# The distance projection turned by four mirrors so that a tile multiplies 192 columns where it multiplied 196, and the last addition of a unit moved to GpSimd

## The chip, the cores and the metric

One Trainium2 chip, all 8 cores. The cores run the same program on different output channels and exchange nothing. A time is device microseconds (us) of the slowest core for one execution. The kernel before takes 1245.63 us, the median of three runs (1245.14, 1245.63, 1249.95).

## The reference, cut to what matters

The input x is 32 images of 256 channels, 56x56 pixels, fp32.

```
y  = relu(batchnorm(depthwise_conv3x3(x)))          # statistics over all images and pixels
q  = proj_w @ y + proj_b                            # 256 channels to D=64, per pixel
dist[e] = |q|^2 + |p_e|^2 - 2 q.p_e                 # distance to E=4 prototypes p_e of 64 numbers
weights = softmax(-|gamma| * dist)                  # over the 4 prototypes
mixed   = sum_e weights[e] * (expert_w[e] @ y)      # 4 experts, 256 to 256 channels each
out     = relu(batchnorm(mixed) + x)
```

Written with z = proj_w @ y and c_e = p_e - proj_b, the distance is |z|^2 - 2 z.c_e + |c_e|^2. A rotation or reflection of the 64-dimensional space, applied to both proj_w and the c_e, changes neither |z|^2 nor z.c_e.

## The kernel before, in words

Each core owns 32 of the 256 output channels, but needs y for all channels, so every core computes the whole first convolution.

**First stage** (0 to about 650 us). The 256 channels are done as 128 pairs. A pair is loaded into one of four slots (`X_SLOTS`), ScalarE (`copy_below`, L638) and VectorE (`copy_beside`, L763) each build a part of the halo from it, TensorE convolves it (L512, eight fp32 matmuls of 392 columns), ScalarE copies the result from PSUM to one of three stage slots (L662), VectorE takes its statistics (L803, L807), GpSimd keeps the last 224 columns (L610) and issues the small corner loads (L333, L340, L341), and SyncE stores the rest to DRAM and issues the load of pair p+4 once pair p is convolved. VectorE's iteration p is: `copy_beside(p+2)`, wait for the copy of pair p, four statistics, their aggregation. At p = 16 `prepare()` computes small constants. The program of each engine is written out by hand; the engines meet in semaphores alone.

**Between the stages.** TensorE folds the prototypes into four extra weight columns (`linear`, L524) and sums |c_e|^2 (L526), VectorE copies these (L831, L832) and computes the batch norm's scale and shift, which ScalarE needs for y.

**Second stage** (about 655 to 1190 us). The 100352 pixels are 784 tiles of 128, taken in 99 units: 2 tiles, 6 tiles, and then 8 tiles each. y of a unit has three slots. For a unit u of 8 tiles:

- ScalarE makes y of the unit in two activations, one for each half of the channels (`make_y`, L681).
- TensorE multiplies each tile with both halves of `weights` (L544): 128 expert columns (4 experts x 32 channels), 64 projection columns, 4 linear columns, 196 in all. The stationary operand is y, the moving one the weights. Each matmul is two records in the trace, so a unit of 8 tiles is 32 records. PSUM holds two units.
- ScalarE squares the 64 projection columns (L692).
- VectorE adds the constant to the four linear columns (L863), sums the squares (L865), adds, takes the smallest, subtracts (L867 to L869).
- ScalarE takes the exponential (L695).
- VectorE sums, inverts, forms the gates (L874 to L876), multiplies the 128 expert columns of each tile by them (L877), adds experts 0,1 to 2,3 (L881), and adds the two that are left into `mixture` (L882). In idle time between these it takes statistics of finished mixture (`measure`, L851).

ScalarE's program in this stage sets the order of the work around the change:

```
for u in range(UNITS):
    if u + 1 < UNITS:
        make_y(u + 1)
    act.wait_ge(unit_done, u + 1)
    ... Square(u)        # L692
    act.wait_ge(beyond_ready, u + 1)
    ... Exp(u)           # L695
```

So y of unit u+2 is made behind Exp(u), and Exp(u) waits for VectorE's L863 to L869 of unit u. SyncE loads the convolution of unit u+3 when unit u is done, beside which it writes the kept columns back to DRAM (units 4 to about 36, `flush`) and loads parts of x for the residual.

**Third stage** (about 1190 to 1250 us). VectorE finishes the statistics of `mixture` (L851, L887), the second batch norm follows, and x is added, on TensorE for seven of 16 pieces and on VectorE and GpSimd for nine.

## Time and profile before

| | us |
|---|---|
| median of three runs | 1245.63 |
| the profiled execution: its own time | 1257.23 |
| its span, slowest core (0) | 1255.3 |
| spans of the eight cores | 1242.0 to 1255.3 |
| TensorE busy | 1022.4 (81%) |
| VectorE busy | 996.8 (79%) |
| ScalarE busy | 853.1 (68%) |
| GpSimd busy | 509.1 (41%) |

The profile's page gives the chain that ended last as 49% TensorE, 35% DMA, 7% ScalarE, 4% VectorE: transfers in the first stage, L544 in the second. The engine names in the rows are PE for TensorE (PEld its weight loads), DVE for VectorE, ACT for ScalarE, POOL for GpSimd, SPq for transfers issued by SyncE. A busy share is an average over stages with different limits, so the stages are read one by one, and within a stage the idle time in front of an instruction and what ended it says more than the share.

### The profile page before, as it was taken

Reading aid. Unit: us, or ns where it says so; the run is one execution under the profiler, and the core shown is the slowest. Engines: PE = TensorE matmul, PEld = TensorE weight load, DVE = VectorE, ACT = ScalarE, POOL = GpSimd, SP = SyncE. Lnnn points to the kernel's source line nnn. Section 1 sums busy time; section 2 is a strip of 40 time slices with the busy share of each in tenths; the row PEclk is TensorE's granted clock in tenths of the full one; section 3 lists DMA queues with packets and bytes.
Section 4 is the critical chain, followed back from the end, with each engine's and each line's share of the span. In section 5 each row is a group of like instructions: output and inputs, shape, how many; then the busy total and the mean of one; then the engine's idle time right before and its main releaser. Section 6 shows DMA issues by size and latency. Waiting matters only on the chain.

```text
span 1255.3 us, 17842 instructions; the slowest of 8 cores (1242.0 to 1255.3 us)
## 1 busy us (share of the span) xinstructions
PE 1022.4 (81%) x6404; PEld 751.3 (60%) x6404; DVE 996.8 (79%) x2055; ACT 853.1 (68%) x757; POOL 509.1 (41%) x655
## 2 busy tenths in 40 slices
PE   7776766767667667766669999999999999999877
PEld 4322322323223223322239899999999999999834
DVE  8767787787877777777776777888988888989996
ACT  5877787787878787887765555656555555666435
POOL 8765777687768677777720000000000000000065
PEclk9988898888889898899989999999999999999979
DMA  8989999999999999999976989896666666666457
GB/s 246 314 286 301 319 324 311 312 323 327 327 314 315 303 329 316 301 320 329 321 251 218 268 266 287 281 287 240 228 221 223 219 222 222 224 226 227 156 208 300
DMA packets 114030, 345.54 MB, mean 275 GB/s; under 512 B 39176, under 2 KB 58920, under 8 KB 105752
## 3 DMA queue, kind: packets, MB, share of 16 engines
q1 hardware_dynamic: 97704, 338.65, 80.4%
q0 software_dynamic: 16128, 5.70, 2.7%
q8 instruction: 51, 0.84, 0.3%
q14 instruction: 35, 0.29, 0.1%
q10 hardware_dynamic: 112, 0.07, 0.0%
HBM read 228.56 MB, written 115.61 MB: 274 GB/s over the span
## 4 chain that ended last, share of the span: by engine, by line
PE 49%; DMA 35%; ACT 7%; DVE 4%; issue 2%; POOL 1%; SPq 1%; ACTq 0%; DVEq 0%; POOLq 0%
PE psum L544 36%; DMA taps_x_kept_then_mixture<-in_x 23%; PE psum L512 10%; DMA conv_scratch<-n_conv_then_y_then_x_own 5%; ACT taps_x_kept_then_mixture L638 5%; DMA n_conv_then_y_then_x_own<-conv_scratch 3%; DMA taps_x_kept_then_mixture<-in_x_last_col 3%; ACT n_conv_then_y_then_x_own L662 1%; PE psum L564 1%; PE psum L576 1%; POOL taps_x_kept_then_mixture L333 1%; DVE taps_x_kept_then_mixture L877 1%; DMA taps_x_kept_then_mixture<-conv_scratch 1%; ACT n_conv_then_y_then_x_own L681 0%; DVE stats L851 0%
## 5 line engine op out<-in xcount | busy, mean ns | idle before, releaser
L512 PE MATMUL psum<-taps_x_kept_then_mixture 128*64 128x392 f32 x2048 | 425.8, 565 | 198.0 <-ACT taps_x_kept_then_mixture L638 161.6
L544 PE MATMUL psum<-xperts_projection_linear,n_conv_then_y_then_x_own 128*128 128x196 f32 x3072 | 511.5, 329 | 3.4 <-ACT n_conv_then_y_then_x_own L681 3.2
L544 PEld LDWEIGHTS psum<-xperts_projection_linear,n_conv_then_y_then_x_own 128*128 128x128 f32 x3072 | 509.2, 190 | 5.6 <-ACT n_conv_then_y_then_x_own L681 5.5
L512 PEld LDWEIGHTS psum<-taps_x_kept_then_mixture 128*64 128x64 f32 x2048 | 181.3, 154 | 402.7 <-issue 390.6
L638 ACT ACTIVATE taps_x_kept_then_mixture<-taps_x_kept_then_mixture 16x2688 f32<-16x2688 f32 x128 | 312.3, 2440 | 114.7 <-DMA taps_x_kept_then_mixture<-in_x 114.1
L763 DVE COPY taps_x_kept_then_mixture<-taps_x_kept_then_mixture 32x2688 f32<-32x2688 f32 x128 | 202.0, 1579 | 138.2 <-DMA taps_x_kept_then_mixture<-in_x 137.6
L803 DVE BATCH_NORM_STATS2 ept_and_stats_then_x_own<-n_conv_then_y_then_x_own 128x6 f32<-128x392 f32 x512 | 252.3, 556 | 5.7 <-ACT n_conv_then_y_then_x_own L662 1.8
L621 POOL TENSOR_TENSOR ept_and_stats_then_x_own<-ept_and_stats_then_x_own,affine 128x1568 f32<-128x1568 f32 (+2 forms) x5 | 14.1, 2851 | 554.8 <-DVE shift_rest L904 554.8
L681 ACT ACTIVATE n_conv_then_y_then_x_own<-n_conv_then_y_then_x_own,affine 128x1024 f32<-128x1024 f32 x192 | 226.7, 1228 | 6.7 <-DMA n_conv_then_y_then_x_own<-conv_scratch 6.7
L333 POOL DMA_DIRECT2D taps_x_kept_then_mixture<-in_x x252 | 229.6, 916 | 2.0 <-DVE taps_x_kept_then_mixture L772 1.7
L662 ACT ACTIVATE n_conv_then_y_then_x_own<-psum 128x1568 f32<-128x1568 f32 x128 | 187.0, 1461 | 19.4 <-PE psum L512 12.0
L695 ACT ACTIVATE exps<-distance_beyond_nearest,gamma_signs 128x32 f32<-128x32 f32 (+1 forms) x99 | 31.8, 321 | 156.0 <-DVE distance_beyond_nearest L869 156.0
L877 DVE TENSOR_TENSOR taps_x_kept_then_mixture<-psum,gates 128x1024 f32<-128x1024 f32 (+1 forms) x99 | 120.1, 1214 | 3.4
L692 ACT ACTIVATE taps_x_kept_then_mixture<-psum 128x512 f32<-128x512 f32 (+1 forms) x99 | 58.6, 592 | 53.9 <-PE psum L544 53.9
L610 POOL COPY taps_x_kept_then_mixture<-n_conv_then_y_then_x_own 128x224 f32<-128x224 f32 x87 | 45.1, 518 | 120.2 <-ACT n_conv_then_y_then_x_own L662 119.9
L340 POOL DMA_DIRECT2D taps_x_kept_then_mixture<-in_x_last_row x126 | 88.8, 705 | 0.0
L341 POOL DMA_DIRECT2D taps_x_kept_then_mixture<-in_x_last_col x126 | 87.0, 691 | 0.0
L881 DVE TENSOR_TENSOR taps_x_kept_then_mixture<-taps_x_kept_then_mixture 128x512 f32<-128x512 f32 (+1 forms) x99 | 67.7, 684 | 2.9
L865 DVE TENSOR_REDUCE q_norm<-taps_x_kept_then_mixture 128x8 f32<-128x512 f32 (+1 forms) x99 | 66.4, 670 | 0.0
L863 DVE TENSOR_TENSOR distances<-psum,constant_of_distance 128x32 f32<-128x32 f32 (+1 forms) x99 | 19.0, 191 | 44.0 <-ACT taps_x_kept_then_mixture L692 42.8
L882 DVE TENSOR_TENSOR taps_x_kept_then_mixture<-taps_x_kept_then_mixture 128x256 f32<-128x256 f32 (+1 forms) x99 | 41.8, 422 | 3.4
L807 DVE BATCH_NORM_AGGREGATE mean_var_by_position<-ept_and_stats_then_x_own 128x2 f32<-128x24 f32 x128 | 33.8, 264 | 4.4
(123 smaller groups left out, 489.0 us busy)
## 6 DMA issues: line engine op xcount, KB each, us to landing
taps_x_kept_then_mixture<-in_x SPq DMA_DIRECT2D x128, 784.0 KB, 13.5
conv_scratch<-n_conv_then_y_then_x_own SPq DMA_DIRECT2D x128, 672.0 KB, 12.6
n_conv_then_y_then_x_own<-conv_scratch SPq DMA_DIRECT2D x82, 1024.0 KB, 6.5
n_conv_then_y_then_x_own<-conv_of_last_columns SPq DMA_DIRECT2D x14, 1024.0 KB, 5.2
out<-taps_x_kept_then_mixture SPq DMA_DIRECT2D x15, 784.0 KB, 3.8
...
ept_and_stats_then_x_own<-in_x_own SPq DMA_DIRECT2D x7, 784.0 KB, 6.6
...
```

The costliest lines, as they stand in the source:

```text
L333: queue.dma_start(x_rows[CORNER_AT:QUAD:CORNER_STEP, s, h * GRID:(h + 1) * GRID - 1, 0:GRID_ROW - N], x[p, CORNER_FROM:len(TOP), h].rearra ...
L340: queue.dma_start(x_ring[CORNER_LAST_ROW, s, :, DOWN:COLS - N], x_last_row[p, across - 2:across, :, N:]).then_inc(landed[s], 16)
L341: queue.dma_start(x_rows[CORNER_LAST_COL, s, :, GRID_ROW - N:], x_last_col[p, SIDE:]).then_inc(landed[s], 16)
L512: done = nc.tensor.matmul(psum[p % 2][h * POS:(h + 1) * POS, j * BANK:j * BANK + SUB], taps_at[:, block % 2, 2 * (p % BLOCK_PAIRS) + h, :] ...
L544: done = nc.tensor.matmul(unit_psum(u)[:, t, 0:COLUMNS], y_of(u)[:, g, t * P:(t + 1) * P], weights[:, g, :], start=g == 0, stop=g == G - 1)
L638: nc.scalar.activation(x_ring[BELOW_AT:BELOW_AT + len(TOP), p % X_SLOTS, :, 0:DOWN], x_ring[BASE_AT:BASE_AT + len(TOP), p % X_SLOTS, :, GR ...
L662: nc.scalar.activation(stage[:, p % STAGE_SLOTS].rearrange("p (j q) -> p j q", q=SUB), psum[p % 2][:, :].rearrange("p (j q) -> p j q", q=B ...
L681: nc.scalar.activation(here, here, ACT.Relu, bias=aff1[:, 1, g:g + 1], scale=aff1[:, 0, g:g + 1]).then_inc(y_ready, 1)
L763: nc.vector.tensor_copy(x_rows[BESIDE_AT:P, s, :, 0:GRID_ROW - N], x_rows[BASE_AT:BASE_AT + QUAD, s, :, N:]).then_inc(beside_copied, 1)
L803: done = nc.vector.bn_stats(st1[:, p % STAGE_SLOTS, 6 * j:6 * (j + 1)], stage[:, p % STAGE_SLOTS, j * SUB:(j + 1) * SUB])
L877: nc.vector.tensor_tensor(prod[:, 0:n], here[:, :, 0:EXPERT_COLS].rearrange("p t (e o) -> p t e o", e=E), gates[:, 0:n].unsqueeze(3).broad ...
L881: step(nc.vector.tensor_tensor(prod[:, 0:n, 0:E // 2], prod[:, 0:n, 0:E // 2], prod[:, 0:n, E // 2:], ALU.add))
```

## The change

The weights lose the four linear columns. In the first stage, VectorE, TensorE and ScalarE compute four Householder mirrors, one for each prototype, that turn the space so that prototype k has components only along the first k+1 axes. `find_mirror(k)` is done at pairs 24, 40, 56 and 72 (a small sum on TensorE, a square root on ScalarE, some 20 small VectorE instructions), `apply_mirror(k)` at pairs 32, 48, 64 and 80 (a matmul of 260 columns and one VectorE instruction). Between the stages TensorE transposes the turned projection rows into `weights` and spreads the 4x4 component table. In the second stage the four scalar products come from the first four projection columns: VectorE multiplies them by the table (128 numbers per partition and unit) and sums fives of them, the fifth being the constant (160 numbers). The last addition of a unit goes to GpSimd; VectorE waits for it one unit later, and once at the end. The separate load of the transposed projection is dropped.

```diff
-COLUMNS = EXPERT_COLS + D + E
+COLUMNS = EXPERT_COLS + D
+SUM_AT = [24, 40, 56, 72]
+APPLY_AT = [p + 8 for p in SUM_AT]
...
     # TensorE, first stage, ahead of the convolution of pair p
+                if p in SUM_AT:
+                    k = SUM_AT.index(p)
+                    pe.wait_ge(turn_sum_ready, k + 1)
+                    nc.tensor.matmul(psum[p % 2][0:D, 0:2], ones[:, 0:D], to_sum[:, :], start=True, stop=True).then_inc(turn_summed, 1)
+                    pe.wait_ge(turn_sum_read, k + 1)
+                if p in APPLY_AT:
+                    k = APPLY_AT.index(p)
+                    pe.wait_ge(mirror_ready, k + 1)
+                    nc.tensor.matmul(psum[p % 2][0:D, 0:E + C], mirror_repeated, to_turn[:, :], start=True, stop=True).then_inc(mirrored, 1)
+                    pe.wait_ge(turn_applied, k + 1)
...
     # GpSimd, second stage
+            for u in range(UNITS):
+                n = TILES_OF[u]
+                pool.wait_ge(halves_added, u + 1)
+                nc.gpsimd.tensor_tensor(mixture[:, TILE_FROM[u]:TILE_FROM[u + 1], :], prod[:, 0:n, 0], prod[:, 0:n, 1], ALU.add
+                                        ).then_inc(mixed_ready, 1)
...
     # ScalarE, first stage, behind the copy of pair p and ahead of copy_below(p + AHEAD)
+                if p + 1 in SUM_AT:
+                    act.wait_ge(turn_norm_ready, SUM_AT.index(p + 1) + 1)
+                    nc.scalar.activation(root[:, :], norm[:, :], ACT.Sqrt).then_inc(turn_root_ready, 1)
...
     # VectorE, first stage, at the end of iteration p
+                if p + 2 in SUM_AT:
+                    find_mirror(SUM_AT.index(p + 2))
+                if p + 2 in APPLY_AT:
+                    apply_mirror(APPLY_AT.index(p + 2))
+                if p == APPLY_AT[-1]:
+                    split_turned()
...
     # VectorE, second stage, unit u
                 dve.wait_ge(squared, u + 1)
-                nc.vector.tensor_tensor(dist[:, 0:n], here[:, :, EXPERT_COLS + D:COLUMNS],
-                                        constant[:, :].unsqueeze(1).broadcast_to([P, n, E]), ALU.add)
+                nc.vector.tensor_tensor(parts[:, 0:n, :, 0:E], here[:, :, EXPERT_COLS:EXPERT_COLS + E].unsqueeze(2).broadcast_to([P, n, E, E]),
+                                        turn[:, :, :].unsqueeze(1).broadcast_to([P, n, E, E]), ALU.mult).then_inc(parts_ready, 1)
+                dve.wait_ge(parts_ready, u + 1)
+                nc.vector.tensor_reduce(out=dist[:, 0:n], in_=parts[:, 0:n], axis=AX.X, op=ALU.add)
                 nc.vector.tensor_reduce(out=q_norm[:, 0:n], in_=squares[:, 0:n], axis=AX.X, op=ALU.add).then_inc(summed_q, 1)
...
+                if u >= 1:
+                    dve.wait_ge(mixed_ready, u)
                 measure(1)
...
-                step(nc.vector.tensor_tensor(prod[:, 0:n, 0:E // 2], prod[:, 0:n, 0:E // 2], prod[:, 0:n, E // 2:], ALU.add))
-                step(nc.vector.tensor_tensor(mixture[:, TILE_FROM[u]:TILE_FROM[u + 1], :], prod[:, 0:n, 0], prod[:, 0:n, 1], ALU.add))
+                nc.vector.tensor_tensor(prod[:, 0:n, 0:E // 2], prod[:, 0:n, 0:E // 2], prod[:, 0:n, E // 2:], ALU.add).then_inc(halves_added, 1)
             assert not to_measure
+            dve.wait_ge(mixed_ready, UNITS)
```

The new VectorE helpers of the first stage, `step(x)` being "issue x and wait for its end":

```diff
+            def find_mirror(k):
+                pivot, column = ident[0:D, k:k + 1], from_bias[:, k:k + 1]
+                dve.wait_ge(ident_ready, 1)
+                step(nc.vector.tensor_tensor(below_pivot[:, :], column, tail[:, :], ALU.mult))
+                nc.vector.tensor_tensor(to_sum[:, 0:1], below_pivot[:, :], below_pivot[:, :], ALU.mult)
+                nc.vector.tensor_tensor(to_sum[:, 1:2], column, pivot, ALU.mult).then_inc(turn_sum_ready, 1)
+                dve.wait_ge(turn_summed, k + 1)
+                nc.vector.tensor_copy(summed_rows[:, :], psum[SUM_AT[k] % 2][0:D, 0:2]).then_inc(turn_sum_read, 1)
+                dve.wait_ge(turn_sum_read, k + 1)
+                nc.vector.tensor_scalar(norm[:, :], summed_rows[:, 0:1], LEAST, None, ALU.max).then_inc(turn_norm_ready, 1)
...
+                dve.wait_ge(turn_root_ready, k + 1)
...
+                nc.vector.tensor_copy(mirror_repeated, mirror[:, :].broadcast_to([D, D])).then_inc(mirror_ready, 1)
+                step(nc.vector.tensor_tensor(tail[:, :], tail[:, :], pivot, ALU.subtract))
+            def apply_mirror(k):
+                dve.wait_ge(mirrored, k + 1)
+                nc.vector.scalar_tensor_tensor(to_turn[:, :], psum[APPLY_AT[k] % 2][0:D, 0:E + C], scaled_mirror[:, 0:1], to_turn[:, :],
+                                               ALU.mult, ALU.add).then_inc(turn_applied, 1)
+                dve.wait_ge(turn_applied, k + 1)
```

Between the stages the two fold matmuls of 4 columns become two transposes of 64 columns, one matmul of 16 columns comes beside the one of 4, and VectorE's copies grow from 8 and 4 numbers to 128, 16 and 4, with one more that writes the constant beside the parts.

## Rows read from the trace of the kernel before

**Rows 1.** Engine busy time by stretch, slowest core (PE, PEld, DVE, ACT, POOL, PEclk, DMA share, GB/s)

```profile
200.00:300.00 100.00, 71.38 (x476) 30.91 (x474) 76.67 (x123) 79.48 (x51) 73.57 (x102) 0.86 0.99 318
...
700.00:800.00 100.00, 97.82 (x584) 96.71 (x585) 77.30 (x200) 58.40 (x74) 0.00 (x0) 1.00 0.88 272
...
1000.00:1100.00 100.00, 100.00 (x605) 100.00 (x605) 88.46 (x226) 59.68 (x76) 0.00 (x0) 1.00 0.63 221
```

**Rows 2.** Timeline of one unit in the second stage: start, us, engine, line; idle before

```profile
1001.17 0.60 ACT L692 ACTIVATE taps_x_kept_then_mixture<-psum 128x512 f32<-128x512 f32 x1 [0.53 <-PE psum L544]
1001.87 0.19 DVE L863 TENSOR_TENSOR distances<-psum,constant_of_distance 128x32 f32<-128x32 f32 x1 [0.37 <-ACT taps_x_kept_then_mixture L692]
1001.98 0.68 DVE L865 TENSOR_REDUCE q_norm<-taps_x_kept_then_mixture 128x8 f32<-128x512 f32 x1
...
1003.36 0.32 ACT L695 ACTIVATE exps<-distance_beyond_nearest,gamma_signs 128x32 f32<-128x32 f32 x1 [1.59 <-DVE distance_beyond_nearest L869]
1003.59 2.36 ACT L681 ACTIVATE n_conv_then_y_then_x_own<-n_conv_then_y_then_x_own,affine 128x1024 f32<-128x1024 f32 x2
...
1004.40 1.22 DVE L877 TENSOR_TENSOR taps_x_kept_then_mixture<-psum,gates 128x1024 f32<-128x1024 f32 x1
1005.66 0.69 DVE L881 TENSOR_TENSOR taps_x_kept_then_mixture<-taps_x_kept_then_mixture 128x512 f32<-128x512 f32 x1
1006.38 0.42 DVE L882 TENSOR_TENSOR taps_x_kept_then_mixture<-taps_x_kept_then_mixture 128x256 f32<-128x256 f32 x1
1006.48 0.60 ACT L692 ACTIVATE taps_x_kept_then_mixture<-psum 128x512 f32<-128x512 f32 x1 [0.53 <-PE psum L544]
```

**Rows 3.** Timeline where TensorE had waited for y: ScalarE and TensorE, 715 to 724 us

```profile
715.06 2.37 ACT L681 ACTIVATE n_conv_then_y_then_x_own<-n_conv_then_y_then_x_own,affine 128x1024 f32<-128x1024 f32 x2 [1.52 <-DMA n_conv_then_y_then_x_own<-conv_scratch]
...
723.10 0.60 ACT L692 ACTIVATE taps_x_kept_then_mixture<-psum 128x512 f32<-128x512 f32 x1 [0.45 <-PE psum L544]
...
717.49 12.71 PE L544 MATMUL psum<-xperts_projection_linear,n_conv_then_y_then_x_own 128*128 128x196 f32 x75 [1.18 <-ACT n_conv_then_y_then_x_own L681]
```

**Rows 4.** Chain of waits: start, us, engine, line; matmuls of second and third stage

```profile
820.32 340.03 PE psum L544 x2048
...
1218.80 2.64 PE psum L564 x8
```

**Rows 5.** Timeline: VectorE instructions with 128 numbers per partition

```profile
651.31 0.29 DVE L813 TENSOR_TENSOR off_mean<-mean_var_by_position,psum 128x128 f32<-128x128 f32 x1 [0.58 <-PE psum L531]
...
660.80 0.28 DVE L865 TENSOR_REDUCE q_norm<-taps_x_kept_then_mixture 128x2 f32<-128x128 f32 x1
```

**Rows 6.** Groups of GpSimd instructions by shape: busy us, mean ns, idle before

```profile
L621 POOL TENSOR_TENSOR ept_and_stats_then_x_own<-ept_and_stats_then_x_own,affine 128x768 f32<-128x768 f32 x1 | 1.8, 1817 | 554.8 <-DVE shift_rest L904 554.8
```

**Rows 7.** Timeline, third stage: VectorE beside a running GpSimd addition

```profile
1203.62 10.61 POOL L621 TENSOR_TENSOR ept_and_stats_then_x_own<-ept_and_stats_then_x_own,affine 128x768 f32<-128x768 f32 x4 [554.83 <-DVE shift_rest L904]
...
1206.13 0.96 DVE L917 TENSOR_TENSOR taps_x_kept_then_mixture<-psum,ept_and_stats_then_x_own 128x768 f32<-128x768 f32 x1
```

**Rows 8.** Timeline, first stage, around the start of one pair on TensorE

```profile
574.21 1.55 DVE L763 COPY taps_x_kept_then_mixture<-taps_x_kept_then_mixture 32x2688 f32<-32x2688 f32 x1 [1.33 <-DMA taps_x_kept_then_mixture<-in_x]
...
576.75 2.85 PE L512 MATMUL psum<-taps_x_kept_then_mixture 128*64 128x392 f32 x16 [2.07 <-ACT taps_x_kept_then_mixture L638]
577.80 0.27 DVE L807 BATCH_NORM_AGGREGATE mean_var_by_position<-ept_and_stats_then_x_own 128x2 f32<-128x24 f32 x1
```

**Rows 9.** Timeline: a small VectorE instruction, and a small matmul with its reader

```profile
653.63 0.16 DVE L822 TENSOR_TENSOR newton<-inverse 128x2 f32<-128x2 f32 x1
...
1198.06 0.64 PE L550 MATMUL psum<-mean_var,mean_of_all_everywhere 128*128 128x32 f32 x2 [11.19 <-DVE mean_var L887]
...
1198.80 0.19 DVE L813 TENSOR_TENSOR off_mean<-mean_var,psum 128x32 f32<-128x32 f32 x1 [0.80 <-PE psum L550]
```

**Rows 10.** The page's DMA issues: count, KB each, median us to landing

```profile
taps_x_kept_then_mixture<-in_x SPq DMA_DIRECT2D x128, 784.0 KB, 13.5
```

**Rows 11.** Timeline: start of the second stage on ScalarE

```profile
655.50 1.09 ACT L681 ACTIVATE taps_x_kept_then_mixture<-taps_x_kept_then_mixture,affine 128x256 f32<-128x256 f32 x2 [2.10 <-DMA taps_x_kept_then_mixture<-conv_scratch]
```

79 lines of the change are left out of this document (56 added, 23 removed).

## The prediction

> **What bounds the kernel now.** I read the busy time by stretch first [rows 1]. In the first stage (200 to 300 us) the 16 DMA engines are busy 0.99 of the time and no compute engine over 0.80: transfers bound it. Late in the second stage (1000 to 1100 us) TensorE is busy 100.00 of 100 us at full granted clock with DMA at 0.63; at 700 to 800 us it is 97.82, with DMA at 0.88. The chain of waits agrees: 340.03 us of L544 without another engine [rows 4]. It holds 2048 records, 32 to a unit, so 64 units at 5.31 us; the squares of two units start at 1001.17 and 1006.48, again 5.31 [rows 2].
>
> That looks like room for 2% of this stage. But the share does not say how far behind TensorE the others are. So I read one unit as a loop [rows 2]. The square of unit u starts at 1001.17. ScalarE then sits idle 1.59 us until VectorE's L863 to L869 are through, takes the exponential, and makes y of unit u+2 from 1003.59 to 1005.95. It is idle 0.53 us again until unit u+1 is done. y of unit u+2 thus hangs on the square of unit u, which hangs on TensorE's end of unit u: a loop through all three engines that spans two units of TensorE. Its length can be read where TensorE did wait [rows 3]: y was ready at 715.06 + 2.37 = 717.43 and TensorE began at 717.49, 0.06 later (I use 0.05, the ends being rounded). The next square came at 723.10, 5.61 after that start: 5.31 of work and 0.30 of hand-over (first weight load, which is hidden otherwise, and the semaphore to ScalarE). The loop is 4.78 (square to y ready, 1005.95 - 1001.17) + 0.05 + 5.31 + 0.30 = 10.44 us for two units. TensorE alone needs 10.62. So the loop has 0.18 us to spare in two units, and this is what the change has to fit in.
>
> **TensorE's columns.** 16 matmuls of 196 columns take 5.31 us, 332 ns each. In the third stage four matmuls of 416, 384, 384 and 384 columns take 2.64 us [rows 4]: 1.68 ns a column against 1.69 here, so cost goes with columns. 192 columns make 5.31 x 192/196 = 5.20 us a unit, 0.11 less. Over 98 units' worth of tiles (784 / 8) that is 10.6 us if nothing else bound. Bounds of the unit: 5.20 and 5.31.
>
> **VectorE ahead of the exponential.** Out goes L863 on 32 numbers, which cost 0.11 from its start to the next start, since L865 overlaps it [rows 2]. In come a multiplication of 128 numbers, 0.29 by an instruction of that size that reads PSUM [rows 5]; a wait for it, 0.03 by the gap between L881 and L882 (5.66 + 0.69 to 6.38) [rows 2]; and a sum over 160 numbers. A sum of 128 takes 0.28 [rows 5] and of 512 takes 0.68 [rows 2], so 160 takes 0.31; the sum of squares behind it again overlaps it by 0.08. New: 0.29 + 0.03 + 0.31 - 0.08 = 0.55, less 0.11 = 0.44 us more in front of the exponential. Bounds: 0.30, if each of the two overlapped fully into its neighbour but for its growth, and 0.55, if 32 short groups cost the sum more than 8 long ones. I take 0.44, as both ends of each interpolation are close.
>
> **The sum for the second stage.** The loop becomes 10.44 + 0.44 - 0.11 = 10.77, or 5.39 a unit, while TensorE alone would need 5.20. The loop takes over and the unit gets 0.08 us longer, not 0.11 shorter. ScalarE by itself (square, wait, exponential, y; back to back) has 4.78 - 0.09 + 0.44 = 5.13 and does not bind. VectorE by itself: out goes L882 with its gap, 0.42 + 0.03, in come 0.44, so its unit stays at the 4.93 of L863's start to L882's end (1001.87 to 1006.80), plus up to 0.3 where statistics are squeezed in; it fits 5.39. From about unit 30 on, 68 units x 0.08 = 5.4 us. The first thirty are partly held up by loads (97.82 of 100 us [rows 1]; the 1.52 us that ScalarE waited for a DMA [rows 3]). Such waits shrink when the unit gets longer, as the load then has more time: I take 0.5 us for these units, bounds -1.2 and 2.4. The stage: +5.9 us. With the bounds of 0.30 and 0.55 it is -0.5 and +11.
>
> **GpSimd's addition.** It reads 256 numbers twice. 768 took 1.82 us [rows 6], so 0.61 in proportion, with a fixed part more; I take 0.7, bounds 0.61 and 1.82. It starts when L881 ends, about 0.3 us behind the next square's start, and VectorE asks for it only when the exponential is released, 2.2 + 0.4 us behind that square. So the wait costs nothing in the loop, and would at a GpSimd instruction of over 2.2 us. Queued behind this wait are only `measure` and the gates, which come after the exponential. At the end it shows: in place of L882 (0.03 + 0.42 + 0.04 to the statistics) comes a hand-over of 0.1 as from ScalarE to VectorE (1001.77 to 1001.87) [rows 2], 0.7, and 0.1 back, 0.4 us more. The last unit's longer chain adds 0.44. Third stage: +0.85 us, bounds 0.7 and 2.
>
> **The mirrors in the first stage.** At the trace's pair that starts on TensorE at 576.75, VectorE's iteration two pairs earlier ends at 578.07 [rows 8]. At pairs 24, 40, 56 and 72 TensorE needs three small instructions from behind that point, 0.2 each with their gaps (0.16 by itself [rows 9]), then a small matmul and its copy, 0.74 from start to reader [rows 9] and 0.2: it starts near 579.7, 2.9 us late. VectorE goes on with about 14 small instructions (2.8 us) and a root on ScalarE (0.3, and 1.3 the first time if a table is loaded), before `copy_beside` of the next pair, 1.55 [rows 8], so that the next pair is some 4.4 us late; it gains back about 1 us a pair. The four applications make a pair 1.9 us late each. If all of it came through: 4 x 4.4 + 4 x 1.9 = 25 us. What hides it is the transfer queue: a load of 784 KB lands 13.5 us after its issue [rows 10], over two and a half pairs of 5 us, so the engines have work in front of a load that is issued 4 us late, and DMA is what bounds. Without that cover the 25 stand. I take 1.0, bounds -0.2 (the dropped load) and 8.
>
> **Between the stages** VectorE copies 148 numbers in place of 12 and writes 32 more, about 0.5 us, of which TensorE's answer covers 0.58 [rows 5]; beyond it ScalarE waits 2.10 us for a load of the first unit [rows 11]. Cost 0; if neither covered, 0.5.
>
> **Sum.** 5.9 + 0.85 + 1.0 = 7.75 us. Against the profiled execution's own 1257.23 (span 1255.3) this gives 1265.0 (span 1263.0). That execution lies 0.9% over the median of the runs shown, but its second stage runs at full clock with the same unit, so I put the same sum on the median: 1245.63 + 7.7 = 1253.3 us.
>
> **Rivals.**
> - A, TensorE stays the bound in the second stage and the columns come through: -10.6 + 0.85 + 1.0 = -8.75, 1236.9 us, faster. For it: 100.00 busy. Against it: with 5.20 in it the loop is 10.33 + x for an added work x, and TensorE's two units are 10.40, so x must be under 0.07 us; from there on half of what is over it comes on each unit. Two instructions can hardly do that. The Trainium skill (Perfetto Trace Analysis, "Identifying the Most-Contended Engine") says to find the engine of highest occupancy and to optimise it first; by that rule this change is right and the time comes out as in A. Chance 0.10.
> - B, the loop binds but the new work is nearer 0.3 us (break-even is 0.28, where loop/2 is 5.31), or ScalarE's part has more room than I read: stage -1 to +2, total 0 to +4, 1247.5 us. Chance 0.17.
> - C, the mirrors come through for a third or more: +8 or more there, 1261 us or above. For it: DMA at 0.99 has nothing to spare, and pairs already differ. Against it: the 13.5 us in the queue. Chance 0.08.
> - D, GpSimd's addition slows VectorE. If the multiplication waited for its end, about 0.4 us more in the loop, 0.2 a unit, 20 us: 1273. Against it: VectorE's L917 took 0.96 for 768 numbers while GpSimd was adding [rows 7], in line with 0.69 for 512 and 1.22 for 1024 [rows 2]. Chance 0.04. The Trainium skill (SBUF — State Buffer, "SBUF: two separate sides") says that a VectorE instruction with two inputs in SBUF and a GpSimd instruction that reads SBUF lock each other out. The multiplication has one input in PSUM and the sums have one input, so by that rule too the loop is left alone; L867, which has two, comes 1 us after the addition's end.
>
> **How the numbers follow.** The forecast has 0.61, its own range 1248.5 to 1258. What a measurement of this kernel tells from no change is 0.5%, 6.2 us: 1239.4 and 1251.9. Of the forecast's 0.61 about 0.15 lie under 1251.9, so same is 0.15 + 0.17 = 0.32; faster is A's 0.10; slower the rest, 0.46 + 0.08 + 0.04 = 0.58. The range of 8 in 10 leaves out A, D and the upper half of C: 1244 to 1261.
>
> **What would show it.** Right: squares 5.39 us apart at 1000 to 1100 us and TensorE no longer 100% busy there, with short waits for ScalarE's L681 in front of L544 in nearly all units; ScalarE's idle time ahead of the exponential up from 1.59 to about 2.03, ahead of the square down from 0.53 to about 0.17; the matmul record down from 329 to about 322 ns; the multiplication near 0.29 and the sum near 0.31. In the first stage pairs 24, 40, 56 and 72 late on TensorE by 3 to 4 us while the stage's end moves by 1. Wrong: squares 5.20 apart (A), under 5.34 (B), a first stage over 4 us longer (C), VectorE's new instructions longer than interpolated (D).

## The result and the profile after

The kernel after takes 1249.38 us against 1245.43 for the kernel before (medians of 20 runs each); the ratio is 1.0031, 95% interval 1.0018 to 1.0044, so 3.9 us slower, 2.2 to 5.5 by the interval. The forecast was 1253.3, 7.7 us slower. The direction is right and so is the loop that the forecast rests on, as the runs below show; the size is about twice the measured one. A change of 3.9 us also lies inside the band (1239.4 to 1251.9) that the prediction counted as no change, with a chance of 0.32 against 0.58 for slower; 20 runs of each kernel resolve less than that band.

Busy time of the engines by stretch, kernel after, slowest core (its columns are those of [rows 1]):

```profile
200.00:300.00 100.00, 68.30 (x472) 29.43 (x470) 80.91 (x160) 78.48 (x51) 71.14 (x100) 0.90 0.98 323
700.00:800.00 100.00, 94.96 (x565) 91.14 (x564) 75.38 (x193) 57.33 (x71) 12.74 (x18) 1.00 0.89 266
1000.00:1100.00 100.00, 99.75 (x599) 96.58 (x598) 87.67 (x221) 60.21 (x76) 13.15 (x19) 1.00 0.65 222
```

At 1000 to 1100 us the matmuls are at 99.75 where they were at 100.00, which looks like nothing. The column behind it says more: weight loads are at 96.58, where they were at 100.00. The count says it best: 599 matmul records in 100 us, where there were 605. TensorE has fewer columns to do in each and gets through fewer of them.

Timeline of a unit, kernel after, to be laid beside [rows 2]:

```profile
1003.22 0.60 ACT L726 ACTIVATE taps_x_kept_then_mixture<-psum 128x512 f32<-128x512 f32 x1 [0.33 <-PE psum L569]
1003.44 0.72 POOL L644 TENSOR_TENSOR taps_x_kept_then_mixture<-taps_x_kept_then_mixture 128x256 f32<-128x256 f32 x1 [4.49 <-DVE taps_x_kept_then_mixture L969]
1003.85 0.29 DVE L947 TENSOR_TENSOR parts_of_distance<-psum,nent_weights_of_distance 128x128 f32<-128x128 f32 x1 [0.49 <-ACT taps_x_kept_then_mixture L726]
1004.18 0.32 DVE L950 TENSOR_REDUCE distances<-parts_of_distance 128x32 f32<-128x160 f32 x1
1004.41 0.68 DVE L951 TENSOR_REDUCE q_norm<-taps_x_kept_then_mixture 128x8 f32<-128x512 f32 x1
...
1005.79 0.32 ACT L729 ACTIVATE exps<-distance_beyond_nearest,gamma_signs 128x32 f32<-128x32 f32 x1 [1.98 <-DVE distance_beyond_nearest L955]
1006.02 2.36 ACT L715 ACTIVATE n_conv_then_y_then_x_own<-n_conv_then_y_then_x_own,affine 128x1024 f32<-128x1024 f32 x2
...
1008.45 0.60 ACT L726 ACTIVATE taps_x_kept_then_mixture<-psum 128x512 f32<-128x512 f32 x1
...
1013.94 0.60 ACT L726 ACTIVATE taps_x_kept_then_mixture<-psum 128x512 f32<-128x512 f32 x1 [0.33 <-PE psum L569]
```

The squares start at 1003.22, 1008.45 and 1013.94: 5.23 and 5.49 us apart in turn, 5.36 in the mean, where they were all 5.31 apart. A pattern that repeats every two units is what a loop over two units can leave; TensorE's own work is the same in every unit. The multiplication takes 0.29, the sum 0.32, GpSimd's addition 0.72. ScalarE waits 1.98 us for the exponential, 0.39 more than the 1.59 of [rows 2]. ScalarE idles 0.33 us ahead of one square and not at all ahead of the next, 0.17 in the mean, the figure that was forecast.

What waited for what, kernel after, 700 to 1170 us (us in total, times, longest):

```profile
ACT exps L729 <- DVE distance_beyond_nearest L955: 170.1, 86, 2.0
PEld psum L569 <- ACT n_conv_then_y_then_x_own L715: 20.3, 48, 1.8
ACT taps_x_kept_then_mixture L726 <- PE psum L569: 13.8, 39, 0.5
PE psum L569 <- ACT n_conv_then_y_then_x_own L715: 4.7, 9, 1.5
```

TensorE's weight loads, whose stationary operand is y, waited for y 48 times in 87 units: in about every second one, where the prediction had named nearly all. The matmul row alone shows 9 such waits, as the matmul ahead of the gap is recorded as still running (a record runs 0.16 us into the next); whoever reads just that row does not see the new bound.

For the other numbers I took the start of every square of units 2 to 98 on all eight cores of each profile. "Unit" is the mean distance from unit 32 to unit 98, "first thirty" that from 2 to 32, "end" is from the last square to the end of the span. The experiments were run in three groups, each beside the kernel before, whose median was 1255.9 (e1 to e4), 1245.9 (e5 to e8) and 1252.1 us (e9 to e11), so ratios are compared and not times.

| kernel | ratio to before, 95% | unit, us | first thirty | units 2 to 98, us | end, us |
|---|---|---|---|---|---|
| before | 1 | 5.32 | 5.42 | 513.6 | 68.5 |
| after | 1.0031 (1.0018 to 1.0044) | 5.36 | 5.44 | 517.1 | 69.3 |
| e1, 196 columns | 1.0078 (1.0059 to 1.0098) | 5.42 | 5.44 | 520.5 | 69.2 |
| e2, no mirrors | 1.0040 (1.0024 to 1.0057) | 5.37 | 5.39 | 515.7 | 69.2 |
| e3, before + GpSimd's addition | 0.9991 (0.9965 to 1.0017) | 5.32 | 5.44 | 513.9 | 68.8 |
| e4, before + three adds | 1.0309 (1.0275 to 1.0343) | 5.75 | 5.65 | 549.0 | 69.9 |
| e5, after + second wait | 1.0048 (1.0028 to 1.0068) | 5.40 | 5.48 | 520.4 | 69.3 |
| e6, e3 + three adds | 1.0167 (1.0092 to 1.0241) | 5.53 | 5.55 | 531.0 | 69.4 |
| e7, after, half of y early | 1.0058 (1.0030 to 1.0085) | 5.35 | 5.52 | 518.8 | 69.1 |
| e8, before, half of y early | 1.0068 (1.0045 to 1.0090) | 5.40 | 5.55 | 523.1 | 68.4 |
| e9, after, halves in turn | 0.9952 (0.9932 to 0.9973) | 5.25 | 5.33 | 506.2 | 69.2 |
| e10, before, halves in turn | 0.9986 (0.9966 to 1.0006) | 5.31 | 5.32 | 510.0 | 68.6 |
| e11, e3 + one add | 1.0004 (0.9984 to 1.0023) | 5.32 | 5.42 | 513.3 | 68.9 |

Units 2 to 98 give +3.5 us and the end +0.8, together 4.3; the measured 3.9 has an interval of 2.2 to 5.5, so these two are the whole of it as far as the runs resolve. (The 5.32 of before holds a few units that still wait for loads; the others are at 5.31.) The ends of the first stage lie 10 us and more apart between cores and between executions of the same kernel, so one profile says nothing on a microsecond there; the ratios have to.

### The profile page after: what moved, and what is told of

Its sections match the earlier page's. It is cut to its first block, busy times and chain, and to the rows that moved or that the text cites. A ratio compares the mean times of both kernels' runs of the same rounds, so it can differ in the third digit from the quotient of the medians.

```text
span 1249.1 us, 18030 instructions; the slowest of 8 cores (1230.1 to 1249.1 us)
## 1 busy us (share of the span) xinstructions
PE 1016.0 (81%) x6422; PEld 733.7 (59%) x6422; DVE 1008.3 (81%) x2143; ACT 852.7 (68%) x761; POOL 577.7 (46%) x754
## 4 chain that ended last, share of the span: by engine, by line
PE 46%; DMA 36%; ACT 6%; DVE 4%; SPq 3%; issue 2%; POOL 2%; ACTq 0%; POOLq 0%; DVEq 0%
PE psum L569 34%; DMA taps_x_kept_then_mixture<-in_x 24%; PE psum L535 8%; DMA n_conv_then_y_then_x_own<-conv_scratch 6%; ACT taps_x_kept_then_mixture L669 3%; DMA taps_x_kept_then_mixture<-in_x_last_col 3%; DMA conv_scratch<-n_conv_then_y_then_x_own 2%; PE psum L589 1%; PE psum L601 1%; ACT n_conv_then_y_then_x_own L715 1%; POOL taps_x_kept_then_mixture L349 1%; SPq L362 1%; ACT n_conv_then_y_then_x_own L693 1%; SPq L419 1%; DVE taps_x_kept_then_mixture L797 1%
## 5 line engine op out<-in xcount | busy, mean ns | idle before, releaser
L535 PE MATMUL psum<-taps_x_kept_then_mixture 128*64 128x392 f32 x2048 | 413.6, 552 | 176.3 <-ACT taps_x_kept_then_mixture L669 139.8
L569 PE MATMUL psum<-experts_projection,n_conv_then_y_then_x_own 128*128 128x192 f32 x3072 | 514.3, 328 | 7.9 <-ACT n_conv_then_y_then_x_own L715 6.4
L569 PEld LDWEIGHTS psum<-experts_projection,n_conv_then_y_then_x_own 128*128 128x128 f32 x3072 | 496.8, 190 | 25.2 <-ACT n_conv_then_y_then_x_own L715 23.5
L535 PEld LDWEIGHTS psum<-taps_x_kept_then_mixture 128*64 128x64 f32 x2048 | 175.3, 150 | 371.2 <-issue 357.1
L644 POOL TENSOR_TENSOR taps_x_kept_then_mixture<-taps_x_kept_then_mixture 128x256 f32<-128x256 f32 (+1 forms) x99 | 71.3, 720 | 478.5 <-DVE taps_x_kept_then_mixture L969 478.5
L349 POOL DMA_DIRECT2D taps_x_kept_then_mixture<-in_x x252 | 235.2, 938 | 2.0 <-DVE taps_x_kept_then_mixture L806 1.7
L965 DVE TENSOR_TENSOR taps_x_kept_then_mixture<-psum,gates 128x1024 f32<-128x1024 f32 (+1 forms) x99 | 120.1, 1214 | 3.4
L357 POOL DMA_DIRECT2D taps_x_kept_then_mixture<-in_x_last_col x126 | 80.2, 636 | 0.0
L947 DVE TENSOR_TENSOR parts_of_distance<-psum,nent_weights_of_distance 128x128 f32<-128x128 f32 (+1 forms) x99 | 28.8, 291 | 46.3 <-ACT taps_x_kept_then_mixture L726 46.1
L962 DVE TENSOR_REDUCE exp_total<-exps 128x8 f32<-128x32 f32 (+1 forms) x99 | 17.8, 180 | 25.1 <-ACT exps L729 25.1
L882 DVE BATCH_NORM_AGGREGATE mean_var_by_position<-ept_and_stats_then_x_own 128x2 f32<-128x24 f32 x128 | 33.8, 264 | 4.4
```

Of the source, the lines that this page charges most:

```text
L349: queue.dma_start(x_rows[CORNER_AT:QUAD:CORNER_STEP, s, h * GRID:(h + 1) * GRID - 1, 0:GRID_ROW - N], x[p, CORNER_FROM:len(TOP), h].rearra ...
L357: queue.dma_start(x_rows[CORNER_LAST_COL, s, :, GRID_ROW - N:], x_last_col[p, SIDE:]).then_inc(landed[s], 16)
L535: done = nc.tensor.matmul(psum[p % 2][h * POS:(h + 1) * POS, j * BANK:j * BANK + SUB], taps_at[:, block % 2, 2 * (p % BLOCK_PAIRS) + h, :] ...
L569: done = nc.tensor.matmul(unit_psum(u)[:, t, 0:COLUMNS], y_of(u)[:, g, t * P:(t + 1) * P], weights[:, g, :], start=g == 0, stop=g == G - 1)
L644: nc.gpsimd.tensor_tensor(mixture[:, TILE_FROM[u]:TILE_FROM[u + 1], :], prod[:, 0:n, 0], prod[:, 0:n, 1], ALU.add).then_inc(mixed_ready, 1)
L965: nc.vector.tensor_tensor(prod[:, 0:n], here[:, :, 0:EXPERT_COLS].rearrange("p t (e o) -> p t e o", e=E), gates[:, 0:n].unsqueeze(3).broad ...
```

## The experiments

**e1: TensorE's columns put back.**

```diff
-COLUMNS = EXPERT_COLS + D
+COLUMNS = EXPERT_COLS + D + E        # the last four are zeros and not read
```

The four columns are set to zero once, in the first stage. TensorE has 196 columns again, and nothing else in the second stage changes.

> The kernel after, but each tile again multiplies 196 columns (four columns of zeros behind the projection). My theory, that a loop over two units (square of unit u, VectorE up to the exponential, y of unit u+2, TensorE's unit u+2) bounds the second stage after the change: the loop of 10.72 us gets 0.11 longer, so a unit goes from 5.36 to 5.41 us, half of TensorE's 0.11; time 3.5 to 5 us above the kernel after (ratio to before about 1.007). Rival, TensorE bounds and something else costs the gain: the full 0.11 comes back, 10.5 us above the kernel after (ratio 1.0115), a unit at 5.47 us. If nothing of it shows (ratio 1.003), TensorE has nothing to do with the bound.

Timeline, e1, ScalarE:

```profile
1000.74 0.60 ACT L726 ACTIVATE taps_x_kept_then_mixture<-psum 128x512 f32<-128x512 f32 x1 [0.16 <-PE psum L569]
...
1006.24 0.60 ACT L726 ACTIVATE taps_x_kept_then_mixture<-psum 128x512 f32<-128x512 f32 x1 [0.34 <-PE psum L569]
...
1011.56 0.60 ACT L726 ACTIVATE taps_x_kept_then_mixture<-psum 128x512 f32<-128x512 f32 x1 [0.16 <-PE psum L569]
```

The squares are 5.50 and 5.32 us apart in turn, 5.41 in the mean; the kernel after has 5.36. TensorE's 0.11 us weighs 0.05, half, as in a loop of two units in which it stands once. Units 2 to 98 are 3.4 us longer than in the kernel after. By the ratios 1.0078 - 1.0031 is 5.9 us, 3 to 9 by the two intervals: above the expected 3.5 to 5, though not clear of it, and clear of the rival's 10.5.

**e2: the mirrors left out.** `find_mirror`, `apply_mirror`, the sums, matmuls and roots of the first stage are not run; the second stage's instructions are the same. The kernel leaves out the turning, so its gates are those of another distance.

> The kernel after with the four mirrors of the first stage left out (no sums, no roots, no applications; the projection stays as it is, so the gates are those of another distance); the second stage runs the same instructions. My theory: the transfers that wait in the queue hide all of the mirrors, the time is that of the kernel after within 1 us (ratio to before about 1.003) and the second stage is unchanged at 5.36 us a unit. Rival, the mirrors come through: the time falls by 4 to 8 us, to or under the kernel before.

Ratio 1.0040 beside 1.0031 of the kernel after: nothing comes back when the mirrors go. The unit is 5.37 beside 5.36. By the two intervals the mirrors cost at most 1.5 us, so a cost of 4 us or more is excluded and one of 1 us isn't. What they do to single pairs is in the trace. Timeline, kernel after, around pair 24, the first mirror:

```profile
136.41 0.26 DVE L882 BATCH_NORM_AGGREGATE mean_var_by_position<-ept_and_stats_then_x_own 128x2 f32<-128x24 f32 x1
136.59 0.09 DVE L836 TENSOR_TENSOR rows_from_pivot<-bias_and_projection_rows,from_pivot_on 64x1 f32<-64x1 f32 x1
...
137.28 0.24 PE L526 MATMUL psum<-square_and_pivot,ones 64*64 64x2 f32 x2 [3.81 <-DVE square_and_pivot L838]
137.56 0.15 DVE L840 COPY norm_and_pivot<-psum 64x2 f32<-64x2 f32 x1 [0.43 <-PE psum L526]
...
137.76 7.14 PE L535 MATMUL psum<-taps_x_kept_then_mixture 128*64 128x392 f32 x32 [0.24 <-DVE norm_and_pivot L840]
...
140.03 0.14 DVE L858 TENSOR_TENSOR from_pivot_on<-from_pivot_on,identity 64x1 f32<-64x1 f32 x1
140.21 1.55 DVE L797 COPY taps_x_kept_then_mixture<-taps_x_kept_then_mixture 32x2688 f32<-32x2688 f32 x1
```

TensorE stood 3.81 us in front of the small sum, and VectorE spent 136.59 to 140.17 on the mirror, 3.6 us, before it could build the next pair's halo. The 3.81 is not the lateness, since TensorE idles ahead of most pairs (2.07 us in [rows 8]). For that I compare the distance from one pair's first matmul to the next one's, in the mean of the eight cores:

| first matmul of | before, us | e2, us | after, us |
|---|---|---|---|
| pairs 24, 40, 56, 72 (a sum) | 4.65 | 4.87 | 6.91 |
| the pair behind each | 4.95 | 4.68 | 4.64 |
| two behind | 5.17 | 5.10 | 4.18 |
| three behind | 5.25 | 5.15 | 4.28 |
| pairs 32, 48, 64, 80 (an application) | 4.76 | 4.85 | 6.66 |

A sum makes its pair 2.0 to 2.3 us late, not 3 to 4, and an application makes it 1.8 to 1.9 us late. The pairs behind come closer together, and within three of them the 2 us are made up: a sum's pair and the three behind it take 20.0 us in the kernel after, 20.0 before and 19.8 in e2. So the delay is real and is gained back before the next one. That loads already on their way allow this is the reading that fits: at 200 to 300 us, after one sum and one application and with more of them inside, the DMA share is 0.98 where it was 0.99. No run takes the queue's cover away to show it.

**e3: GpSimd's addition alone, on the kernel before.**

```diff
     # GpSimd, for each unit
+                pool.wait_ge(halves_added, u + 1)
+                nc.gpsimd.tensor_tensor(mixture[:, TILE_FROM[u]:TILE_FROM[u + 1], :], prod[:, 0:n, 0], prod[:, 0:n, 1], ALU.add
+                                        ).then_inc(mixed_ready, 1)
     # VectorE: L881 without a step, L882 gone, and dve.wait_ge(mixed_ready, u) ahead of measure(1)
```

> The kernel before with nothing but the last addition of a unit moved to GpSimd. My theory: in the loop nothing changes, TensorE bounds at 5.31 us a unit, VectorE has 0.45 us more of idle time in each, and only the end of the stage gets longer by 0.4 us: ratio 1.0003, same. Rival, GpSimd's addition slows VectorE's or ScalarE's work through the memory they share: a unit of 5.36 us or more and 4 us or more on the time (ratio 1.003), which would then be the whole of the change's cost.

Timeline, e3:

```profile
1064.51 0.60 ACT L699 ACTIVATE taps_x_kept_then_mixture<-psum 128x512 f32<-128x512 f32 x1 [0.60 <-PE psum L545]
1064.51 0.72 POOL L620 TENSOR_TENSOR taps_x_kept_then_mixture<-taps_x_kept_then_mixture 128x256 f32<-128x256 f32 x1 [4.59 <-DVE taps_x_kept_then_mixture L890]
1065.14 0.19 DVE L870 TENSOR_TENSOR distances<-psum,constant_of_distance 128x32 f32<-128x32 f32 x1 [0.71 <-ACT taps_x_kept_then_mixture L699]
```

The unit stays at 5.31 and the time is the same (0.9991, interval to 1.0017). The addition costs nothing in the loop, and VectorE's instruction keeps its 0.19 us although it starts while GpSimd's runs. But one number moved: VectorE starts at 1065.14, 0.03 us after the square's end (1064.51 + 0.60 = 1065.11). In [rows 2] it was 0.10 (1001.77 to 1001.87), and the kernel after has 0.03 again (1003.82 to 1003.85). I come back to it in e5.

**e4: more work in front of the exponential, on the kernel before.**

```diff
                 step(nc.vector.tensor_tensor(dist[:, 0:n], dist[:, 0:n], by_tile(q_norm), ALU.add))
+                for _ in range(3):
+                    step(nc.vector.tensor_tensor(unused[:, 0:n], dist[:, 0:n], by_tile(q_norm), ALU.add))
```

> The kernel before with three more small additions of VectorE, 0.23 us each with their gaps and their results unused, in front of the exponential: 0.68 us in the loop. My theory: the loop had 0.18 us to spare in two units, so it becomes 10.44 + 0.68 = 11.12, 5.56 us a unit, 0.25 more; 17 us over 68 units, some 5 in the first thirty, 0.7 at the end: about 22 us (ratio 1.018), and squares 5.31 and 5.81 us apart in turn, or 5.56 each. Rival, the slack is the 0.53 us that ScalarE idles ahead of the square and what is over it costs in full: 5.46 us a unit, about 13 us (ratio 1.010). Rival, TensorE at 100% hides it: ratio 1.0005.

Measured 1.0309, 38 us where 22 were expected: a miss. Timeline, e4, VectorE:

```profile
1021.59 0.42 DVE L885 TENSOR_TENSOR taps_x_kept_then_mixture<-taps_x_kept_then_mixture 128x256 f32<-128x256 f32 x1
1022.04 0.19 DVE L864 TENSOR_TENSOR distances<-psum,constant_of_distance 128x32 f32<-128x32 f32 x1
...
1023.09 0.64 DVE L870 TENSOR_TENSOR unused<-distances,q_norm 128x32 f32<-128x32 f32 x3
...
1027.69 0.19 DVE L864 TENSOR_TENSOR distances<-psum,constant_of_distance 128x32 f32<-128x32 f32 x1
```

L864 starts 0.03 us after L885 ends, with no wait for the square: VectorE itself is the bound, 5.65 us a unit (1022.04 to 1027.69) and 5.77 where it takes statistics. Its own sum of [rows 2], 4.93 + 0.03, plus 0.68 is 5.65. I had worked out the loop and left out the engine, although the prediction had its 4.93. This also says what GpSimd's addition is for: with L882 still on VectorE, the change's 0.44 us would have made its unit 4.96 + 0.44 = 5.40, no shorter than the loop, and 5.5 with the 0.12 that statistics add here. That is an estimate; the version was not run.

**e5: a second wait in front of the multiplication.**

```diff
+                if u >= 1:
+                    dve.wait_ge(halves_added, u)          # VectorE's own, over long ago
                 dve.wait_ge(squared, u + 1)
                 nc.vector.tensor_tensor(parts[:, 0:n, :, 0:E], ...
```

> The kernel after with one more wait of VectorE in front of the one for the square: for its own addition of the unit before (halves_added), which ended long ago. The traces so far show VectorE starting 0.10 us after the square's end in the kernel before, where two waits stand in front of the instruction, and 0.03 in the kernel after and with the GpSimd addition alone, where one stands. My theory: it is the second wait that costs 0.07, and it is what my 0.44 us of added work lacked (0.38 measured). Then this kernel shows 0.10 again, the loop is 10.72 + 0.07 = 10.79, a unit 5.39 to 5.40 us as forecast, and the time 2.5 to 3.5 us above the kernel after (ratio to before about 1.0055). Rival, the 0.03 comes from the kind of instruction or from the length of the idle time: the gap stays 0.03, the unit 5.36, ratio 1.003.

Timeline, e5:

```profile
1063.16 0.60 ACT L726 ACTIVATE taps_x_kept_then_mixture<-psum 128x512 f32<-128x512 f32 x1 [0.33 <-PE psum L569]
...
1063.86 0.29 DVE L949 TENSOR_TENSOR parts_of_distance<-psum,nent_weights_of_distance 128x128 f32<-128x128 f32 x1 [0.51 <-ACT taps_x_kept_then_mixture L726]
...
1068.39 0.60 ACT L726 ACTIVATE taps_x_kept_then_mixture<-psum 128x512 f32<-128x512 f32 x1
```

The square ends at 1063.76 and the multiplication starts at 1063.86: 0.10 again, with the same instruction as in the kernel after. ScalarE's wait is 2.04, the unit 5.40. So the wait and not the instruction makes the 0.07 us, and half of it arrives in the unit (5.36 to 5.40). It is no single case: over units 32 to 97 of all eight cores the hand-over is 0.10 us throughout in the kernel before, 0.03 throughout in the kernel after and in e3, and 0.10 to 0.13 in e5. In the time the difference from the kernel after is not resolved (1.0048 and 1.0031, the intervals overlap); it is in the units of all eight cores, whose means agree within 0.01 us in each kernel.

**e6: e3 with the three additions of e4.** Both edits are shown above.

> The kernel before with the last addition moved to GpSimd and three more small additions of VectorE in front of the exponential (0.68 us, results unused). The earlier trial without the move ran into VectorE's own sum, 4.97 + 0.68 = 5.65 us a unit and 5.77 with statistics; here VectorE has 5.2, with statistics up to 5.4. My theory: only the loop is left, 10.44 - 0.07 (one wait fewer) + 0.68 = 11.05, a unit of 5.52 to 5.53 us, with squares unevenly apart in turn or even; some 19 us, ratio 1.0155. Rival, what is over the 0.53 us of ScalarE's idle time costs in full, 5.39 to 5.46 us a unit: ratio 1.006 to 1.010. Rival, VectorE is still the bound: 5.65 or more, ratio 1.025.

Timeline, e6:

```profile
1063.62 0.60 ACT L700 ACTIVATE taps_x_kept_then_mixture<-psum 128x512 f32<-128x512 f32 x1 [0.34 <-PE psum L546]
...
1064.25 0.19 DVE L871 TENSOR_TENSOR distances<-psum,constant_of_distance 128x32 f32<-128x32 f32 x1 [0.45 <-ACT taps_x_kept_then_mixture L700]
...
1068.95 0.60 ACT L700 ACTIVATE taps_x_kept_then_mixture<-psum 128x512 f32<-128x512 f32 x1
```

5.33 here and 5.72 in turn, 5.53 in the mean, ratio 1.0167: as the loop has it, with 0.61 net in it (0.68 less 0.07). Only four executions stand behind the ratio, and its interval (1.0092 to 1.0241) takes in 1.010, the top of the first rival; the unit of 5.53 on all eight cores lies outside that rival's 5.39 to 5.46.

**e7 and e8: half of y made earlier.** In both, ScalarE's order is the only edit.

```diff
+            make_y(1)
             for u in range(UNITS):
-                if u + 1 < UNITS:
-                    make_y(u + 1)
                 ... Square(u)
+                if u + 2 < UNITS:
+                    make_y(u + 2, [0])        # first half, in the wait for VectorE
                 act.wait_ge(beyond_ready, u + 1)
                 ... Exp(u)
+                if u + 2 < UNITS:
+                    make_y(u + 2, [1])
```

> The kernel after, with ScalarE making the first half of y of unit u+2 between the square and the exponential of unit u, in the 1.98 us that it waits there, and the second half behind the exponential. My theory: this takes 1.1 us out of the loop, 9.6 us against TensorE's 10.40, so TensorE bounds again with its 192 columns: 5.20 us a unit, and the change gives at last what it was to give; over 66 units 10 us under the kernel after, in the first thirty 1 to 2 more, the end unchanged: ratio to before 0.993 to 0.995, below both kernels. Rival, the earlier wait for the load holds up the exponential in the first thirty units, or VectorE (5.1 to 5.2 a unit) bounds: ratio 0.997 to 1.000, a unit at 5.25 or more. Rival, TensorE had never been freed: ratio 1.003.

> The kernel before with the same reordering of ScalarE alone. My theory: TensorE bounds there and the loop has room already, so nothing is gained after the first thirty units: 5.31 us a unit, ratio 0.998 to 1.001. Rival, the reordering is a gain by itself and has nothing to do with the change's loop: ratio 0.995 or lower.

Both missed: 1.0058 and 1.0068. Timeline, e7, ScalarE:

```profile
706.52 0.60 ACT L727 ACTIVATE taps_x_kept_then_mixture<-psum 128x512 f32<-128x512 f32 x1 [1.17 <-PE psum L569]
708.26 1.24 ACT L717 ACTIVATE n_conv_then_y_then_x_own<-n_conv_then_y_then_x_own,affine 128x1024 f32<-128x1024 f32 x1 [1.14 <-DMA n_conv_then_y_then_x_own<-conv_scratch]
709.41 0.30 ACT L732 ACTIVATE exps<-distance_beyond_nearest,gamma_signs 128x32 f32<-128x32 f32 x1
```

What waited for what, e7, 700 to 1160 us:

```profile
ACT n_conv_then_y_then_x_own L717 <- DMA n_conv_then_y_then_x_own<-conv_scratch: 53.1, 43, 2.4
ACT exps L732 <- DVE distance_beyond_nearest L960: 34.7, 44, 0.9
PE psum L569 <- DVE taps_x_kept_then_mixture L970: 9.8, 19, 1.3
```

ScalarE waits 53.1 us in 43 units for a load, 6.6 in the kernel after. The load of unit u+3 is issued when unit u is done, and there are three slots. On the page of the kernel after a load of 1 MB takes 7.1 us to land. There, unit u is done at 1003.2 and y of unit u+3 is begun at 1011.25, 8.0 us later; begun behind the square of unit u+1 (1008.45 + 0.60) it would want its load 5.8 us after that end, and the load isn't there. It now stands in front of the exponential, and through the gates in front of the PSUM of a later unit: the last row. A held-up load was the rival for the first thirty units, and it holds for all. e8 shows the price by itself, 1.0068 on a kernel whose loop had room.

**e9 and e10: TensorE takes the halves in turn.** This takes y's second half out of the loop without asking for a load any earlier.

```diff
-                pe.wait_ge(y_ready, G * (u + 1))
...
-                for t in range(TILES_OF[u]):
-                    for g in range(G):
+                for g in range(G):
+                    pe.wait_ge(y_ready, G * u + g + 1)
+                    for t in range(TILES_OF[u]):
                         done = nc.tensor.matmul(unit_psum(u)[:, t, 0:COLUMNS], y_of(u)[:, g, t * P:(t + 1) * P],
-                                                weights[:, g, :], start=g == 0, stop=g == G - 1)
+                                                weights[:, g, :], start=g == 0 and t % 2 == 0, stop=g == G - 1 and t % 2 == 1)
```

Two tiles share a PSUM bank, hence the two flags: the bank's first matmul opens it for both.

> The kernel after, with TensorE taking the first half of the channels for all tiles of a unit and then the second half, and waiting for each half of y by itself. The load of a unit is wanted no earlier than in the kernel after, which is what held up the earlier trial. My theory: y's second half falls out of the loop, 10.72 - 1.13 = 9.6 us against TensorE's 10.40, so a unit takes 5.20 us where VectorE takes no statistics; where it takes the large ones, the other loop, through the gates and PSUM (the gated product ends some 5.27 us behind the end of TensorE's unit and frees the PSUM of unit u+2), gives about 5.28. 7 to 9 us under the kernel after, ratio to before 0.9945 to 0.997. Rival, TensorE is not what binds behind the loop: a unit stays over 5.30, ratio 1.000 or more.

> The kernel before with the same order on TensorE alone. My theory: TensorE bounds there already and nothing but a little of the waits in the first thirty units goes: 5.31 us a unit, ratio 0.998 to 1.000. Rival, the new order is itself the gain: ratio 0.996 or lower.

Busy time by stretch, e9:

```profile
1000.00:1100.00 100.00, 100.00 (x612) 98.54 (x611) 89.39 (x226) 60.46 (x76) 13.79 (x19) 1.00 0.66 224
```

Timeline, e9, ScalarE:

```profile
1061.74 0.60 ACT L726 ACTIVATE taps_x_kept_then_mixture<-psum 128x512 f32<-128x512 f32 x1
...
1067.05 0.60 ACT L726 ACTIVATE taps_x_kept_then_mixture<-psum 128x512 f32<-128x512 f32 x1 [0.15 <-PE psum L569]
...
1072.25 0.60 ACT L726 ACTIVATE taps_x_kept_then_mixture<-psum 128x512 f32<-128x512 f32 x1
```

What waited for what, e9, 700 to 1150 us:

```profile
PEld psum L569 <- DVE taps_x_kept_then_mixture L965: 5.7, 10, 0.8
...
PE psum L569 <- ACT n_conv_then_y_then_x_own L715: 1.1, 3, 0.5
```

612 records in 100 us, units of 5.20 and 5.31 in turn here. Ratio 0.9952: 6 us faster than before, 3.4 to 8.5 by the interval, and the only kernel here that beats both. TensorE's waits for y are down from 20.3 us on weight loads to 1.1 in all; what is left in units with statistics is a wait for the gated product (L965) that frees PSUM, the second loop that the expectation named at 5.28. e10, the same order on the kernel before, gives 0.9986, within its interval of nothing: the unit is TensorE's 5.31, and only the first thirty get shorter (5.42 to 5.32). Of the 7.4 us that e9 gains over the kernel before in units 2 to 98, 3.6 are thus the order's alone. The other 3.8, and the unit under 5.31, come only with the 192 columns: by the ratios e9 is 4 us below e10, 1 to 8 by the two intervals. So the columns pay once the loop has room for them, though with less than the 10.6 us that they would give if nothing else bound.

**e11: the threshold.** e3 with one more addition, that is e6 with one in place of three:

```diff
-                for _ in range(3):
+                for _ in range(1):
```

> The kernel before with the last addition on GpSimd and one more small addition of VectorE in front of the exponential, 0.23 us. My theory has a threshold: the loop is 10.44 - 0.07 + 0.23 = 10.60 us, still under TensorE's 10.62, so the unit stays at 5.31 and the time moves by the 0.4 + 0.2 us at the end: ratio 1.0005, although ScalarE's wait ahead of the exponential grows by a seventh. Rival, any added work in front of the exponential costs half of itself or all of it: 5.42 or 5.53 us a unit, ratio 1.006 or 1.012.

Timeline, e11, ScalarE:

```profile
1061.75 0.60 ACT L700 ACTIVATE taps_x_kept_then_mixture<-psum 128x512 f32<-128x512 f32 x1 [0.38 <-PE psum L546]
1064.10 0.32 ACT L703 ACTIVATE exps<-distance_beyond_nearest,gamma_signs 128x32 f32<-128x32 f32 x1 [1.75 <-DVE distance_beyond_nearest L879]
...
1067.06 0.60 ACT L700 ACTIVATE taps_x_kept_then_mixture<-psum 128x512 f32<-128x512 f32 x1 [0.38 <-PE psum L546]
```

ScalarE waits 1.75 us, 0.23 more than in e3, and the squares are 5.31 apart: ratio 1.0004. The net work in the loop is 0.16 us here (0.23 less 0.07), under the 0.18 of slack, and it is free. With 0.61 in e6, half of what is over the slack is paid in each unit: (0.61 - 0.18) / 2 = 0.22, and 5.31 + 0.22 = 5.53. Between 0.16 and 0.61 the threshold was not narrowed further.

## Why the prediction was right or wrong

- **What bounds, and the loop of 10.44 us**: right. It was read from rows of before alone, and with the measured inputs it gives the unit of the kernel after and of e1, e5 and e6 within 0.01 us: 5.36, 5.41, 5.39 and 5.53 worked out, 5.36, 5.42, 5.40 and 5.53 measured. The two-unit pattern (5.23, 5.49) was foretold for e4 but not for the change itself, where "squares 5.39 us apart" and waits "in nearly all units" stood; with that pattern TensorE waits in about every second unit (48 of 87).
- **TensorE's columns**: right. 5.20 a unit shows in the short intervals of e9. The sign named for it was wrong: the matmul record went from 329 to 326 ns (medians), not to 322, since in both kernels a record runs 163 ns into the next. The distance from one record's start to the next shows the columns, 166 ns before and 162.5 after, and 32 of these are 5.31 and 5.20 us.
- **VectorE ahead of the exponential**: this is the step that failed, as the term of the sum that was mis-sized. The instructions cost what was interpolated (0.29 for 0.29, 0.32 for 0.31, and the sum of squares starts 0.56 behind the multiplication for 0.55). But the term was 0.44 and is 0.38: I took the 0.10 us hand-over from the square to VectorE as fixed, and it is 0.03 as soon as the last `step` of a unit goes, because then one wait stands in front of the instruction and not two (e3 takes the wait away and e5 puts one back). It is a side effect of moving the addition, in a place that the addition does not touch. With 0.38 the loop is 10.44 + 0.38 - 0.11 = 10.71, a unit 5.36, 0.05 longer than 5.31 and not 0.08: 68 units give 3.4 us where the sum had 5.4. A loop with 0.18 us of slack makes the result a small difference, so a seventh off in the term is over a third off in the sum.
- **The first thirty units**: +0.5 us for 0.5 (5.42 to 5.44 a unit). Their spread over the cores is larger than that, 5.37 to 5.61 in the kernel after, so the match is partly luck.
- **GpSimd's addition**: right. 0.72 us for 0.7, no cost in the loop, and VectorE asks for it at about 1005.7 when it ended at 1004.16. The end got 0.8 us longer (68.5 to 69.3) for 0.85. Timeline, kernel after, the last unit:

```profile
1184.83 0.69 DVE L969 TENSOR_TENSOR taps_x_kept_then_mixture<-taps_x_kept_then_mixture 128x512 f32<-128x512 f32 x1
1185.60 0.72 POOL L644 TENSOR_TENSOR taps_x_kept_then_mixture<-taps_x_kept_then_mixture 128x256 f32<-128x256 f32 x1 [4.21 <-DVE taps_x_kept_then_mixture L969]
1186.35 2.65 DVE L935 BATCH_NORM_STATS2 stats<-taps_x_kept_then_mixture 128x6 f32<-128x96 f32 x16 [0.83 <-POOL taps_x_kept_then_mixture L644]
```

- **The mirrors**: the 1.9 us of an application was right. A sum makes its pair 2.0 to 2.3 us late where 2.9 stood, and the pair behind it no later still, where 4.4 stood. The 1.0 us on the whole is not confirmed: without the mirrors the ratio is not lower, and up to 1.5 us are not excluded. If they cost nothing, this is the second, smaller part of the overshoot.
- **The rivals**: A (full gain) fell by the 5.36. The Trainium skill's rule to optimise the engine of highest occupancy first (Perfetto Trace Analysis, "Identifying the Most-Contended Engine") pointed to A; for TensorE the page goes by the busy share of the weight loads, which [rows 1] has at 100.00 too. TensorE was indeed the bound, but its relief was bought with 0.38 us of work on a loop that stood 0.09 us a unit behind it. Without that work the loop would have been 10.44 - 0.11 = 10.33 us, under TensorE's 10.40, and the columns would have come through; that is an estimate, no run has it. After e9's reorder the same columns pay. D fell with e3. The Trainium skill's rule (SBUF — State Buffer, "SBUF: two separate sides"), that a VectorE instruction with two inputs in SBUF and a GpSimd instruction that reads SBUF lock each other out, let one expect so: the multiplication has one input in PSUM, and at 1003.85, beside GpSimd's 1003.44 to 1004.16, it took its 0.29. No instruction with two inputs in SBUF ran beside GpSimd's in that unit, so the lock itself is not shown. C fell with e2. B was stated as a loop with added work nearer 0.3 us and 0 to +4 us in all; the measured 3.9 lies at its upper end, between it and the forecast, while the unit of 5.36 is over the 5.34 that was to be B's sign. I gave the forecast 0.61 and B 0.17, which was too steep for a term whose bounds were 0.30 and 0.55.
